# Reordering the instruction streams of a fused attention and FFN layer between its two halves

## The diff under test

The change only moves instructions: no instruction is added, removed or resized. The orders of the passage are rewritten on TensorE, ScalarE, GpSimd and VectorE. In the loop over FFN steps, TensorE's step starts at another point of its round, with the convolution, second contraction and expansions 2 to 5 now at its end; ScalarE's third silu moves from the end of a step to the start of the next; left taps 2 and 3 and middle taps 2 and 3 swap places, and left tap 5 goes behind the second output copy. On GpSimd, finish(4), the addition of batch 4 to the output, comes ahead of round_pooled(6) where it stood behind it.

```diff
--- before.py
+++ after.py
@@ -591,16 +591,6 @@
             def feed(i, par):
 
                 live = stages(i)
-                if live[1]:
-                    convolve(i + 1)
-                if live[-1]:
-                    contract(i - 1, 1 - par, 1)
-                else:
-                    pe.wait_ge(s["h1_ready"], 2 * B)
-                    keep_warm(10, bank[6])
-                if live[2]:
-                    for c in range(2, 6):
-                        expand(i + 2, c)
                 if live[0]:
                     contract(i, par, 0)
                 if live[1]:
@@ -615,38 +605,45 @@
                 if live[3]:
                     expand(i + 3, 0)
                     expand(i + 3, 1)
+                if live[2]:
+                    convolve(i + 2)
+                if live[0]:
+                    contract(i, par, 1)
+                if live[3]:
+                    for c in range(2, 6):
+                        expand(i + 3, c)
 
             gather_values(B - 2, 0, 0)
             for c in range(SC):
                 score_cols(B - 1, c)
             gather_values(B - 2, 0, 1)
-            expand(0, 0)
+            for c in range(3):
+                expand(0, c)
             gather_values(B - 2, 0, 2)
-            expand(0, 1)
+            expand(0, 3)
             turn_y(B - 2, 0, 0)
-            expand(0, 2)
-            expand(0, 3)
+            expand(0, 4)
             gather_values(B - 2, 0, 3)
-            expand(0, 4)
+            expand(0, 5)
             turn_y(B - 2, 0, 1)
-            expand(0, 5)
             project(B - 2, 0)
             expand(0, 6)
+            project(B - 2, 1)
+            expand(0, 7)
             gather_values(B - 1, 1, 0)
-            expand(0, 7)
-            project(B - 2, 1)
             expand(1, 0)
             gather_values(B - 1, 1, 1)
             expand(1, 1)
+            convolve(0)
             gather_values(B - 1, 1, 2)
-            convolve(0)
-            gather_values(B - 1, 1, 3)
             expand(1, 2)
             turn_y(B - 1, 1, 0)
-            for c in range(3, 6):
-                expand(1, c)
+            expand(1, 3)
+            gather_values(B - 1, 1, 3)
+            expand(1, 4)
+            expand(1, 5)
+            project(B - 1, 0)
             turn_y(B - 1, 1, 1)
-            project(B - 1, 0)
             expand(1, 6)
             turn_top(0)
             project(B - 1, 1)
@@ -654,10 +651,13 @@
             expand(1, 7)
             expand(2, 0)
             expand(2, 1)
+            convolve(1)
+            pe.wait_ge(s["h1_ready"], 2 * B)
+            keep_warm(10, bank[6])
+            for c in range(2, 6):
+                expand(2, c)
             for i in range(B - 2):
                 feed(i, i % 2)
-            convolve(B - 1)
-            contract(B - 3, 1, 1)
             contract(B - 2, 0, 0)
             contract(B - 2, 0, 1)
             turn_top(B - 1)
@@ -901,6 +901,8 @@
             def feed(i, par):
 
                 live = stages(i)
+                if live[2]:
+                    silu(i + 2, par, 2)
                 if live[3]:
                     middle_tap(i + 3, 1)
                     middle_tap(i + 3, 0)
@@ -912,15 +914,15 @@
                     put_o(i, par, 0)
                 if live[3]:
                     silu(i + 3, 1 - par, 0)
+                    left_tap(i + 3, 3)
                     left_tap(i + 3, 2)
-                    left_tap(i + 3, 3)
+                    middle_tap(i + 3, 3)
                     middle_tap(i + 3, 2)
-                    middle_tap(i + 3, 3)
                     left_tap(i + 3, 4)
-                    left_tap(i + 3, 5)
                 if live[0]:
                     put_o(i, par, 1)
                 if live[3]:
+                    left_tap(i + 3, 5)
                     middle_tap(i + 3, 4)
                     middle_tap(i + 3, 5)
                     copy_chunk(i + 3, 0)
@@ -929,95 +931,94 @@
                     copy_scale(i + 2)
                 if live[3]:
                     silu(i + 3, 1 - par, 1)
-                    silu(i + 3, 1 - par, 2)
 
             for c in range(SC):
                 exponent(B - 1, 1, c)
             for t in range(3):
                 layer_norm(B - 3, t)
             middle_tap(0, 0)
+            middle_tap(0, 1)
+            left_tap(0, 2)
             layer_norm(B - 3, 3)
-            middle_tap(0, 1)
-            put_yt(B - 2, 0)
-            left_tap(0, 2)
             middle_tap(0, 2)
             left_tap(0, 3)
+            put_yt(B - 2, 0)
+            middle_tap(0, 3)
+            left_tap(0, 4)
             silu(0, 0, 0)
+            put_yt(B - 2, 1)
             left_tap(0, 5)
-            middle_tap(0, 3)
+            middle_tap(0, 4)
+            silu(0, 0, 1)
+            middle_tap(0, 5)
             scale_up(B - 3)
-            middle_tap(0, 5)
-            round_up(B - 3, 0)
-            put_yt(B - 2, 1)
-            left_tap(0, 4)
-            round_up(B - 3, 1)
-            middle_tap(0, 4)
             put_h1(B - 2, 0)
-            round_up(B - 3, 2)
             copy_chunk(0, 0)
             put_h1(B - 2, 1)
+            copy_chunk(0, 1)
+            round_up(B - 3, 0)
             silu(0, 0, 2)
-            copy_chunk(0, 1)
-            round_up(B - 3, 3)
+            round_up(B - 3, 1)
             middle_tap(1, 0)
             middle_tap(1, 1)
+            round_up(B - 3, 2)
             layer_norm(B - 2, 0)
-            silu(0, 0, 1)
-            layer_norm(B - 2, 1)
+            round_up(B - 3, 3)
             silu_last(0, 0, 0)
             silu_last(0, 0, 1)
+            layer_norm(B - 2, 1)
+            left_tap(1, 2)
+            put_yt(B - 1, 0)
+            middle_tap(1, 2)
             layer_norm(B - 2, 2)
+            left_tap(1, 3)
+            layer_norm(B - 2, 3)
+            left_tap(1, 4)
             silu(1, 1, 0)
-            put_yt(B - 1, 0)
-            left_tap(1, 2)
-            left_tap(1, 4)
-            middle_tap(1, 2)
-            middle_tap(1, 4)
-            layer_norm(B - 2, 3)
+            middle_tap(1, 3)
+            left_tap(1, 5)
             put_yt(B - 1, 1)
-            left_tap(1, 3)
-            left_tap(1, 5)
-            put_h1(B - 1, 0)
-            middle_tap(1, 3)
-            scale_up(B - 2)
             middle_tap(1, 5)
             copy_chunk(1, 0)
+            put_h1(B - 1, 0)
+            scale_up(B - 2)
+            middle_tap(1, 4)
+            round_up(B - 2, 0)
             put_h1(B - 1, 1)
             copy_scale(0)
-            round_up(B - 2, 0)
             copy_chunk(1, 1)
             silu(1, 1, 1)
             silu(1, 1, 2)
             round_up(B - 2, 1)
             middle_tap(2, 0)
             middle_tap(2, 1)
+            layer_norm(B - 1, 0)
+            silu_last(1, 1, 0)
             round_up(B - 2, 2)
-            silu_last(1, 1, 0)
-            layer_norm(B - 1, 0)
-            silu_last(1, 1, 1)
             layer_norm(B - 1, 1)
             round_up(B - 2, 3)
-            left_tap(2, 3)
+            silu_last(1, 1, 1)
             layer_norm(B - 1, 2)
             left_tap(2, 2)
+            left_tap(2, 3)
             layer_norm(B - 1, 3)
+            silu(2, 0, 0)
             left_tap(2, 4)
-            silu(2, 0, 0)
             left_tap(2, 5)
             for c in range(2, 6):
                 middle_tap(2, c)
             scale_up(B - 1)
             round_up(B - 1, 0)
+            round_up(B - 1, 1)
             copy_chunk(2, 0)
-            round_up(B - 1, 1)
             round_up(B - 1, 2)
             copy_scale(1)
+            round_up(B - 1, 3)
             copy_chunk(2, 1)
-            round_up(B - 1, 3)
             silu(2, 0, 1)
-            silu(2, 0, 2)
             for i in range(B - 3):
                 feed(i, i % 2)
+            silu(B - 1, 1, 2)
             silu_last(B - 1, 1, 0)
             silu_last(B - 1, 1, 1)
             output_scale(B - 3, 1)
@@ -1187,30 +1188,31 @@
                 if live[3]:
                     for c in range(2, 6):
                         add_side(i + 3, c)
-                if i < B - 4:
+                if live[0]:
                     finish(i)
-                round_pooled(i + 2, par)
-
+                if live[2]:
+                    round_pooled(i + 2, par)
+
+            quantise(B - 4)
             root(B - 3)
-            quantise(B - 4)
             high_part(B - 4)
-            low_part(B - 4)
             weigh(B - 1, 1, 0)
             weigh(B - 1, 1, 1)
+            add_side(0, 3)
+            add_side(0, 2)
+            low_part(B - 4)
+            add_side(0, 4)
             add_side(0, 5)
-            add_side(0, 2)
-            add_side(0, 4)
-            add_side(0, 3)
             root(B - 2)
             quantise(B - 3)
             high_part(B - 3)
+            add_side(1, 2)
             low_part(B - 3)
-            add_side(1, 4)
-            add_side(1, 2)
             add_side(1, 3)
             add_side(1, 5)
+            add_side(1, 4)
```

(44 more changed lines are left out.)

## The program it belongs to

```python
h = level_emb[levels(x)] * 0.15                      # B, T, C = 8, 512, 256
# attention, 16 heads of 16, causal
q, k, v = split(layernorm(h) @ w_attn)
h = h + softmax(mask(q @ k.T * 16 ** -0.5)) @ v @ w_proj
# FFN, hidden size 1024
def bit_linear(x, w):                                # rows to int8 steps, weights to -1, 0, 1
    return act_quant(x) @ weight_quant(w).T
g = bit_linear(layernorm(h), w1)
g = depthwise_conv1d(g, conv_w, conv_b)              # 3 taps along the sequence
h = h + bit_linear(silu(g), w2)
```

## Baseline

| | before |
|---|---|
| median of 3 runs | 252.7 us (252.69 to 253.73) |
| the profiled execution's own time | 253.45 us |
| its span, first to last instruction | 251.7 us |
| TensorE busy | 235.2 us (93%) |
| VectorE busy | 212.2 us (84%) |
| ScalarE busy | 204.1 us (81%) |
| GpSimd busy | 167.1 us (66%) |
| mean granted TensorE clock | 0.998 |

### Its profile

One profiled execution on the slowest core, in us unless ns is written; L12 is line 12 of the kernel. 1 busy time (PEld: TensorE's weight loads), 2 busy tenths in 40 slices (PEclk: granted clock), 3 DMA queues, 4 the chain that ended last, 5 costly groups with the idle time before them and its releaser, 6 DMA issues.

```text
span 251.7 us, 4471 instructions
## 1 busy us (share of the span) xinstructions
PE 235.2 (93%) x1512; PEld 147.9 (59%) x1520; DVE 212.2 (84%) x374; ACT 204.1 (81%) x356; POOL 167.1 (66%) x160
## 2 busy tenths in 40 slices
PE   7988899999999999899999999999999999998794
PEld 4743477777867777657567354454545545364563
DVE  3888889898878787484799998998999999899874
ACT  4665864868686868889999999998989989899630
POOL 5044524689899897596855769959195591936954
PEclk9999999999999999999999999999999999999999
DMA  5900000004040404030021004040202020020053
GB/s 189 382 2 3 1 0 3 1 0 86 0 83 4 85 0 83 3 65 19 3 56 28 3 0 86 3 83 0 83 4 83 1 69 17 3 83 0 19 193 126
DMA packets 22247, 12.28 MB, mean 49 GB/s; under 512 B 17248, under 2 KB 21600, under 8 KB 21968
## 3 DMA queue, kind: packets, MB, share of 16 engines
q1 hardware_dynamic: 21952, 11.73, 17.2%
q10 hardware_dynamic: 272, 0.26, 0.3%
HBM read 3.60 MB, written 4.19 MB: 31 GB/s over the span
## 4 chain that ended last, share of the span: by engine, by line
PE 26%; ACT 25%; DVE 23%; issue 13%; POOL 9%; DMA 1%; ACTq 1%; SPq 0%; POOLq 0%; another core or an unknown queue 0%; DVEq 0%
PE bank L416 8%; DVE r L1471 7%; POOL pre L1136 7%; ACT hid L862 5%; ACT xn L750 4%; ACT pre L839 4%; ACT hid L870 4%; PE bank L513 3%; PE bank L393 3%; DVE pre L1461 2%; DVE stats L1329 2%; POOL st L1083 2%; PE bank L587 2%; DVE bank L1297 2%; ACT wa L830 1%
## 5 line engine op out<-in xcount | busy, mean ns | idle before, releaser
L513 PE MATMUL bank<-xs_t,w1t 128*128 128x512 f16 x256 | 60.4, 379 | 1.4 <-DVE pre L1461 0.5
L1136 POOL TENSOR_TENSOR pre<-pre,wa 128x511 f32<-128x511 f32 x24 | 29.9, 1273 | 32.0 <-DVE pre L1461 32.0
L513 PEld LDWEIGHTS bank<-xs_t,w1t 128*128 128x128 f16 x256 | 23.4, 98 | 29.2 <-DVE pre L1461 2.1
L1076 POOL TENSOR_TENSOR hid<-hid,count 128x1024 f32<-128x1024 f32 x15 | 35.1, 2360 | 7.4 <-ACT hid L728 7.4
L1461 DVE SCALAR_TENSOR_TENSOR pre<-bank,cws,pre 128x511 f32<-128x511 f32 x48 | 33.8, 738 | 3.6 <-ACT pre L839 3.4
L839 ACT ACTIVATE pre<-bank,cb,cws 128x512 f32<-128x512 f32 x48 | 35.5, 799 | 0.9 <-PE bank L513 0.4
L1471 DVE TENSOR_REDUCE r<-hid 128x512 f32<-128x4096 f32 x8 | 35.3, 4411 | 1.0 <-ACT hid L870 1.0
L393 PEld LDWEIGHTS bank<-v_blk,hid 128*128 128x128 f32 x256 | 31.0, 192 | 5.7 <-DVE y_norm L1317 3.3
L862 ACT ACTIVATE hid<-pre 128x1024 f32<-128x1024 f32 x24 | 28.6, 1196 | 4.8 <-POOL pre L1136 4.8
L393 PE MATMUL bank<-v_blk,hid 128*128 128x68 f32 x256 | 31.6, 274 | 0.7 <-DVE y_norm L1317 0.6
L416 PE MATMUL bank<-wp,y_t 128*128 128x256 f32 x128 | 32.0, 380 | 0.0
(11 more groups left out here) (167 smaller groups left out, 502.1 us busy)
## 6 DMA issues: line engine op xcount, KB each, us to landing
out<-h SPq DMA_DIRECT2D x6, 512.0 KB, 2.9
hid<-in_w SPq DMA_DIRECT2D x2, 1024.0 KB, 7.7
wa<-in_w_attn SPq DMA_DIRECT2D x1, 768.0 KB, 4.6
out<-h SPq DMA_DIRECT2D x2, 256.0 KB, 2.5
wp<-in_w_proj SPq DMA_DIRECT2D x1, 256.0 KB, 8.9
out<-h SPq DMA_DIRECT2D x2, 128.0 KB, 2.4
out<-h ACTq DMA_DIRECT2D x1, 256.0 KB, 2.7
shared<-in_emb SPq DMA_DIRECT2D x1, 128.0 KB, 2.1
```

The source lines that it names most:

```text
L513: mm = nc.tensor.matmul(bank[c % 4][:, :], w1t[:, j, c * P:(c + 1) * P], xs_t[:, b, a, :, j, :], start=(j == 0 and a == 0), stop=(j == DC ...
L1076: nc.gpsimd.tensor_tensor(e, e, count[:, r:r + 1, :].broadcast_to([P, 2, T]), ALU.mult).then_inc(s["weighted"], 1)
L1136: nc.gpsimd.tensor_tensor(pre[:, c % 4, 1:T], pre[:, c % 4, 1:T], side[SIDE.index(c)][:, 1:T], ALU.add).then_inc(side_added[c], 1)
```

## Measured

Run time stayed within half a per cent, up by 0.34%.

| | before | after |
|---|---|---|
| median | 252.75 us (22 runs, 252.66 to 253.84) | 253.37 us (22 runs, 252.88 to 254.75) |
| ratio of after to before | | 1.0034, 95% interval 1.0022 to 1.0046 |
| profiled execution, own time | 253.45 us | 253.36 us |
| its span | 251.7 us | 251.6 us |
| ScalarE busy in the page | 204.1 us | 204.0 us |

The 22 times after fall into two groups. Thirteen lie at 252.88 to 253.38 us with a mean granted clock of 0.997 or more (their median is 253.02 us), one at 253.95 us, and eight at 254.53 to 254.75 us with a clock of 0.990 to 0.993. Before, 18 of 22 lie at 252.66 to 252.93 us and none above 253.84 us. The two profiled executions have nearly the same span because the one of before was itself a long one, 253.45 us against the median of 252.75 us; so the profiles are compared here from a common mark, not by their spans.

The account below looks back on a forecast made before the run. The prediction took a ring through find_top to bound the 15.12 us FFN steps (0), ScalarE the passage (-0.5 us) and TensorE's contraction chain the tail (+0.7 us): +0.2 us, 252.9 us, range 251.7 to 254.3 us.

Parts of the forecast that it names:

- the passage: From the last attention work to the first full FFN step: bound by ScalarE, reordering expected to give -0.5 us.
- FFN steps: The repeated loop steps, from one find_top on VectorE to the next: expected to stay at 15.12 us, change 0.
- The forecast's sum: Whole kernel: steps 0, stretch before them -0.5 us, end of the kernel +0.7 us, together +0.2 us, 252.9 us.
- a passage that stalls: Slow case: the reordered stretch from last attention work to first full step meets new stalls, up to 254.5 us.
- The tail: End of the kernel: GpSimd adds batch 4 ahead of rounding batch 6, delaying TensorE's contraction of batch 6, +0.7 us.

## Looking back

### Why the forecast held, and what it left out

The forecast was +0.2 us, 252.9 us, with a range of 251.7 to 254.3 us. The measured change is +0.62 us in the medians, 252.75 to 253.37 us, and 0.34% (0.86 us) by the ratio. **The main cause of the measured slowdown is one moved GpSimd instruction: the addition of batch 4 (2.33 us) now stands ahead of the rounding of batch 6 (2.09 us), for which TensorE's contraction waits.** With that one instruction put back in the changed kernel, the median was 252.35 us instead of 253.03 us, and 0.9992 (0.9982 to 1.0003) of the kernel before. It costs twice: 0.77 us by the later start, as the traces have it (0.63 us between the medians of the ordinary executions), and another 1.67 us in about four of ten executions, by a clock that falls.

The forecast's sum describes the ordinary executions, which moved by 253.02 - 252.75 = 0.27 us. That the median came out inside the range is in part luck: eight of the 22 executions took 254.53 us or more, above the range, and had they been more than half, as with the addition alone moved in the kernel before (four of six), the median would have been one of them (it was 254.93 us there). The upper end of the range was meant for a passage that stalls, and it didn't stall.

- **The FFN steps were expected to stay at 15.12 us.** Right: four steps took 60.51 us before and 60.51 us after. The loop was cut at another point, which moves nothing in the written-out program, and the swapped taps had slack.
- **The passage was expected to give 0.5 us, at most ScalarE's idle 1.66 us.** The bound was right: ScalarE's busy time stayed at 56.4 us and its idle time fell by 0.57 us, so the stretch is 0.56 us shorter. The bound was the busy time of one engine, and it can be read before any reordering is tried. The size within it, a third of the idle time, was a guess that came out; the reason given for it, that GpSimd weighs the attention earlier, is true of the order (104.94 instead of 109.90 us), but no run shows that the gain comes from it. The four traced kernels with the new passage took 57.54 to 57.57 us for it; one with the old passage and the new tail took 161.87 - 103.93 = 57.94 us, so against that one the gain is 0.40 us. The timed difference, 252.35 against 252.72 us, is as large, but its interval reaches no change.
- **The tail was expected to lose 0.7 us.** Right in mechanism and size: the contraction starts 1.73 us behind the last find_top instead of 0.96 us. The old order had slack there only because ScalarE's copies set the start of the contraction; the rounding had been over at 235.44 us and the contraction started at 237.15 us, 1.7 us later, and the addition takes 2.33 us, more than that slack. (The difference is 0.6 us, and the contraction starts another 0.09 us behind the rounding.) The step that decides is comparing the moved time with the slack of the consumer, and then following the consumer to the end: the transposes of find_top's result wait behind the contraction in TensorE's order. The forecast put the slack of find_top against the contraction's end at 0.15 us; by the trace of before it was 0.19 us (find_top ends at 240.61 us, the contraction at 240.80 us). This changes nothing, since the contraction is the later of the two.
- **What the sum had no term for is the granted clock.** The sum took TensorE's contraction as 3.65 us whatever stands ahead of it. In 14 of 34 executions of the changed kernel (22 beside the kernel before and 12 more later) the mean clock is 0.993 or less, and 13 of the 14 take 254.5 us or longer. In a traced execution of this kind, with the old passage and only the addition moved, the clock was 0.50 (1.2 GHz) from 238 to 240 us, behind a wait of 2.04 us without a matmul, and the contraction took 5.32 us. With seven filler matmuls in the wait of the changed kernel, which left 1.18 us without one, none of 11 executions had a clock under 0.997, and with the addition put back none of 11 showed the long time of 254.6 us. A longer wait of TensorE in the passage, 1.03 instead of 0.39 us, was there in both kernels, and it was missing in the one that fell, so it is not the cause. In the profiled changed kernel the wait is 2.02 us as well and the clock stays at 1.00, so a wait of that length makes the fall possible and not certain. The share of long executions moves the average by 8/22 x 1.6 = 0.6 us, more than the 0.2 us of the forecast; this is why the ratio says 0.34% where the ordinary executions alone differ by about 0.3 us (253.02 against 252.75 us).
- The Trainium skill, in "TensorE: Matmul & The Clock Gate", Part 1, says that the array's clock is gated to half when the engine has been idle. The trace of the long execution agrees: the clock fell to 0.50 behind a wait. The Trainium skill, in the same part, says that the moment at which the clock goes up varies from run to run. What varies here is the fall: the same program shows it in some executions and not in others. The idle time that the Trainium skill names there for a fall is longer than the wait that was enough here, 2.04 us in the trace, and the measurement decides.

What stays open: no execution of the changed kernel itself was traced while its clock was low; that it falls in the same place is concluded from the same times and mean clocks, and from the kernels without the long wait. Open too is whether the longer wait of TensorE in the passage, 1.03 us, costs anything at all. It is in the kernel with the addition put back, at no visible price, and it wasn't tried alone. Which of the moves in the passage gave the 0.5 us wasn't separated either.

### What to carry to other kernels

When work is moved ahead of something that another engine waits for, compare its duration with that consumer's slack: here 2.33 us against 1.7 us turned an addition that nobody waited for into part of the chain, and it ate the gain of a whole reordered passage (0.56 us against 0.77 us). Where the consumer is TensorE, look at the wait without matmuls as well as at the delay, since here a second, longer group of times with a lower mean clock came of it; cheap filler matmuls in the wait took that group away here. Compare several executions with their clocks, for one profile would have shown either group.

### What the runs showed of the hardware

- In an engine that is 93% busy over the whole kernel, a wait of 2.04 us was followed by a fall to the lower clock, 0.50, in one traced execution. Times and mean clocks say the same of many others. With 1.18 to 1.28 us without a matmul ahead of the contraction no execution was of the long kind (0 of 29 before, 0 of 11 with the addition put back, 0 of 11 with filler); with 2.02 to 2.04 us, 17 of 40 were (13 of 34 with the change, 4 of 6 with the addition alone moved). The waits are from one or two traces of each kernel. In the traced fall the clock came back while the contraction ran, and was 1.00 from 242 us on.
- The start of the kernel can have a fall of its own. In one execution of the kernel with the addition put back the clock was 0.74 and 0.50 from 10 to 14 us, and the execution took 253.36 instead of about 252.3 us. Three of the 29 runs of the kernel before have a clock of 0.993 and 253.56 to 253.70 us, which would fit the same, but no trace of one was taken.
